# A selective scan fused with a ternary feed-forward layer: the order of work in a period, three buffers for B and C, the ternary pass on GpSimd

**Profiler page.** How to read it: one execution, slowest core, us unless ns; L and a number is a source line. 1 busy time by engine, 2 the same in 40 slices (tenths; PEclk the granted TensorE clock), 3 DMA queues, 4 the chain that set the end, 5 groups by cost and what they waited for, 6 DMA issues and landing times.

```text
span 839.2 us, 7774 instructions
## 1 busy us (share of the span) xinstructions
PE 602.0 (72%) x2260; PEld 231.5 (28%) x2260; DVE 695.8 (83%) x830; ACT 551.6 (66%) x797; POOL 520.8 (62%) x250
## 2 busy tenths in 40 slices
PE   6664647776649595978677785958686868695985
PEld 3211113424225132323132222322222222232442
DVE  3479788988879999989998999898989889857574
ACT  4577854735668776777768585858585857554772
POOL 1027362635445878696878778687878686785531
PEclk9655668777778687887879696979686869596998
DMA  4488842607732111131311111233111111000000
GB/s 96 111 258 277 288 147 62 203 26 207 233 93 71 39 50 36 52 80 50 88 50 39 38 50 27 53 88 94 45 51 38 32 34 36 13 14 0 14 26 26
DMA packets 38457, 67.80 MB, mean 81 GB/s; under 512 B 10848, under 2 KB 13408, under 8 KB 36240
## 3 DMA queue, kind: packets, MB, share of 16 engines
q1 hardware_dynamic: 38416, 67.31, 28.1%
HBM read 46.32 MB, written 4.46 MB: 61 GB/s over the span
## 4 chain that ended last, share of the span: by engine, by line
PE 37%; DVE 33%; ACT 14%; issue 9%; POOL 6%; DMA 1%; DVEq 0%; SPq 0%; ACTq 0%; POOLq 0%
DVE hb L983 13%; PE y_ps L1389 9%; PE ring L1470 8%; DVE dbu_ps L974 8%; PE ring L1410 6%; PE du_ps L1376 5%; PE ring L1348 4%; ACT dA L730 4%; POOL hb L578 2%; PE ring L1324 2%; POOL hb L556 2%; DVE h_max L1137 2%; DVE u L929 2%; POOL h L563 1%; PE ring L1358 1%
## 5 line engine op out<-in xcount | busy, mean ns | idle before, releaser
L578 POOL TENSOR_TENSOR hb<-hb,c_rep 128x2048 f32<-128x2048 f32 x63 | 285.0, 4524 | 92.0 <-DVE hb L983 83.3
L983 DVE TENSOR_TENSOR_SCAN hb<-dA,dbu_ps 128x1024 f32<-128x1024 f32 x128 | 292.1, 2282 | 7.0 <-ACT dA L730 0.3
L974 DVE TENSOR_TENSOR dbu_ps<-du_ps,b_rep 128x1024 f32<-128x1024 f32 x128 | 157.6, 1231 | 18.1 <-issue 5.6
L730 ACT ACTIVATE dA<-dl_rep,a_neg 128x511 f32<-128x511 f32 x252 | 160.4, 710 | 13.3 <-DMA dl_rep<-delta 8.2
L1389 PE MATMUL y_ps<-hb,sel_s 128*32 128x512 f32 x512 | 132.5, 661 | 14.6 <-POOL hb L578 13.1
L1376 PE MATMUL du_ps<-du,sel_q 32*128 32x512 f32 x128 | 84.0, 740 | 73.1 <-DVE dbu_ps L974 73.0
L563 POOL TENSOR_TENSOR h<-h,up_sb 128x1024 f32<-128x1024 f32 x24 | 57.1, 2380 | 70.9 <-ACT up_sb L749 70.9
L1470 PE MATMUL ring<-w3T,hT 128*128 128x512 fp8e4 x256 | 85.1, 507 | 19.0 <-issue 19.0
L1446 PE MATMUL ring<-ident,h 128*128 128x128 f16 x192 | 23.8, 303 | 71.4 <-ACT h L788 71.3
L788 ACT ACTIVATE h<-h,h_sc 128x1024 f32<-128x1024 f32 x24 | 26.2, 1140 | 57.8 <-DVE h_sc L1158 57.8
L556 POOL TENSOR_TENSOR h<-h,g3b 128x1024 f32<-128x1024 f32 x24 | 56.3, 2368 | 8.9 <-ACT work L809 8.5
(11 more groups left out here) (165 smaller groups left out, 981.2 us busy)
## 6 DMA issues: line engine op xcount, KB each, us to landing
dl_rep<-delta SPq DMA_DIRECT2D x252, 64.0 KB, 2.0
h<-in_L_ffn_w_dram SPq DMA_DIRECT2D x8, 1024.0 KB, 7.9
x<-in_L_ffn_w_dram SPq DMA_DIRECT2D x8, 1024.0 KB, 6.0
up_sb<-in_L_ffn_w_dram SPq DMA_DIRECT2D x8, 1024.0 KB, 6.3
xt<-in_x_dram SPq DMA_DIRECT2D x16, 256.0 KB, 4.0
b_rep<-bc_scratch SPq DMA_DIRECT2D x16, 256.0 KB, 4.5
c_rep<-bc_scratch SPq DMA_DIRECT2D x16, 256.0 KB, 5.0
out_dram<-x SPq DMA_DIRECT2D x16, 256.0 KB, 2.0
```

The lines of the kernel that those rows point to most:

```text
L578: g.tensor_tensor(hb[:, s % 4, :, :], hb[:, s % 4, :, :], c_rep[:, :, :], ALU.mult)\
L730: ins = a.activation(dA[:, s % 2, i, 1:L], dl[:, 1:L], ACT.Exp, scale=a_neg[:, s % 16, i:i + 1])
L974: v.tensor_tensor(dbu_ps[:, :, :], du_ps[:, :].unsqueeze(1).to_broadcast([P, 2, L]), b_rep[:, b % 2, 2 * half:2 * half + 2, :], ALU.mult). ...
L983: v.tensor_tensor_scan(hb[:, s % 4, 2 * half:2 * half + 2, :].rearrange("p a l -> p (a l)"), dA[:, s % 2, 2 * half:2 * half + 2, :].rearra ...
```

**Starting point.**

- measured, median of three: 839.81 us (837.37 to 841.45)
- profiled execution, its own time: 840.96 us
- profiled span: 839.2 us
- TensorE busy: 602.0 us, 72%
- VectorE busy: 695.8 us, 83%
- ScalarE busy: 551.6 us, 66%
- GpSimd busy: 520.8 us, 62%
- product with C on GpSimd (L578): 63 of 4524 ns
- scan on VectorE (L983): 128 of 2282 ns
- mean granted TensorE clock: 0.793 of full speed

**Task.**

```python
# x1 = x + tanh(g_xattn) * ssm(ctx, layernorm(x));  out = x1 + tanh(g_ffn) * ffn(layernorm(x1))
x = jnp.einsum('ed,bld->bel', in_proj_w, hidden_states)            # 512 channels, 512 positions, batch 4
xc = causal_depthwise_conv(x, conv_w, 4 taps)
u = jax.nn.silu(xc + conv_b[None, :, None])
x_dbl = jnp.einsum('ke,bel->bkl', x_proj_w, u)
dt_lo, Bm, Cm = x_dbl[:, :16], x_dbl[:, 16:32], x_dbl[:, 32:]
delta = jax.nn.softplus(jnp.einsum('er,brl->bel', dt_proj_w, dt_lo) + dt_proj_b[None, :, None])
A = -jnp.exp(A_log)                                                # 512 x 16
for t in range(512):                                               # a scan over the positions
    state = state * jnp.exp(d_t[..., None] * A) + (d_t * u_t)[..., None] * B_t[:, None, :]
    y_t = jnp.einsum('ben,bn->be', state, C_t)
y = (y + D[None, :, None] * u) * jax.nn.silu(z)                    # z = layernorm(x)

def _linear_bit(x, w, g):                                          # w: 2048 x 512 twice, then 512 x 2048
    xq = round_to_int8_by_row(g * rmsnorm(x))
    s = jnp.mean(jnp.abs(w))
    wq = jnp.round(jnp.tanh(w / (s + EPS))) * jnp.arctanh(s)
    return jnp.einsum('bsd,od->bso', xq, wq)
h = jax.nn.silu(_linear_bit(x, w1, g1)) * _linear_bit(x, w2, g2)
ffn = _linear_bit(h, w3, g3)
```

**Patch.**

- TensorE: the broadcast for the next step is issued inside the down projection, after 4 of its 16 matmuls (q = 2), and between the first gate and the first up product (q = 3), where it stood behind them. In periods 0 to 4 the input projection stands ahead of the broadcast.
- VectorE: the row output stands behind the second input product of the fourth step. From period 5 on the convolution taps stand behind the scan and the second input of q = 1, the gated product behind the maxima, and the first part of the softplus fix (`lost_digits`) behind the second scan.
- ScalarE: `silu_z` and `silu_u` stand ahead of the gate and up evacuations. In q = 0 the exponentials are split in two halves, with the squares and the tap between them.
- GpSimd: `times_up` of the first half moves from q = 3 to the next q = 0, behind `times_c`. The ternary pass `tern` and the series for alpha (`alpha_small`) move here from VectorE.
- B and C share three buffers in turn, where B had two and C one; C of a batch entry is loaded once the last inputs of the entry before are formed, not once its last product with C is.

Left out of the diff below: declarations, the other uses of `b_rep` and `c_rep`, the eight constant columns `odd_inv`, and the signatures `exps(s, halves=range(2))` and `gate_up(ft, c, s_next=None)`.

```diff
--- before
+++ after
@@ -36,6 +36,7 @@
 NT = B * L // P
 LAG_F, LAG_G, LAG_O = ET, ET + 1, ET + 2
 TAIL = KQ - LAG_F
+EARLY = ET + 1
 NB = 4
 XB = 2
 WB = 3
...
@@ -327,6 +330,12 @@
                 return x1[:, 1, :, :]
             return (h, None, up_sb)[j % WB][:, :].rearrange("p (t d) -> p t d", t=4)
 
+        def b_rep(b):
+            return bc_rep[:, 2 * b % 3, :, :]
+
+        def c_rep(b):
+            return bc_rep[:, (2 * b + 1) % 3, :, :]
+
         def hidden(ft):
 
             return h[:, :] if ft < TAIL else hb[:, ft - TAIL, :, :].rearrange("p a l -> p (a l)")
...
@@ -389,17 +398,17 @@
                 sp.dma_start(scratch[b], xdbl[DR:DR + 2 * NS, :]).then_inc(sc_out, 16)
                 sp.wait_ge(sc_out, 16 * (b + 1))
                 if b >= 2:
-                    sp.wait_ge(dbu_done, 32 * (b - 1))
+                    sp.wait_ge(hc_done, 16 * (b - 1))
                 for lo in range(4):
-                    sp.dma_start(b_rep[32 * lo:32 * lo + 32, b % 2, :, :],
+                    sp.dma_start(b_rep(b)[32 * lo:32 * lo + 32, :, :],
                                  scratch[b, NH * lo:NH * (lo + 1), :].partition_broadcast(32))\
                       .then_inc(ld_b[b % 2], 16)
 
             def load_c(b):
                 if b >= 1:
-                    sp.wait_ge(hc_done, 16 * b)
+                    sp.wait_ge(dbu_done, 32 * b)
                 for lo in range(4):
-                    sp.dma_start(c_rep[32 * lo:32 * lo + 32, :, :],
+                    sp.dma_start(c_rep(b)[32 * lo:32 * lo + 32, :, :],
                                  scratch[b, NS + NH * lo:NS + NH * (lo + 1), :].partition_broadcast(32))\
                       .then_inc(ld_c, 16)
 
...
@@ -575,19 +586,38 @@
                 pool.wait_ge(scan_done, 2 * (s + 1))
                 if s % 16 == 0:
                     pool.wait_ge(ld_c, 64 * (s // 16 + 1))
-                g.tensor_tensor(hb[:, s % 4, :, :], hb[:, s % 4, :, :], c_rep[:, :, :], ALU.mult)\
+                g.tensor_tensor(hb[:, s % 4, :, :], hb[:, s % 4, :, :], c_rep(s // 16), ALU.mult)\
                  .then_inc(hc_done, 1)
 
             def first_half_c():
 
                 s = Q * KQ - 1
                 pool.wait_ge(scan_done, 2 * s + 1)
-                g.tensor_tensor(hb[:, s % 4, 0:2, :], hb[:, s % 4, 0:2, :], c_rep[:, 0:2, :], ALU.mult)\
+                g.tensor_tensor(hb[:, s % 4, 0:2, :], hb[:, s % 4, 0:2, :], c_rep(B - 1)[:, 0:2, :], ALU.mult)\
                  .then_inc(hc_first, 1)
 
             def z_rstd(k):
                 pool.wait_ge(zvar, k + 1)
                 g.tensor_tensor(zsc[:, k % 2, 1:2], zsc[:, k % 2, 0:1], half_neg[:, :], ALU.pow).then_inc(zrstd, 1)
+
+            def tern(c):
+
+                pool.wait_ge(*chunk_ld(WCH + c))
+                if c == 0:
+                    pool.wait_ge(w_inv_done, 1)
+                g.tensor_scalar(whole_chunk(c), whole_chunk(c), w_inv[:, c // 4:c // 4 + 1], MAGIC,
+                                ALU.mult, ALU.add).then_inc(w_tern, 1)
+
+            def alpha_small():
+
+                pool.wait_ge(w_mean, 1)
+                link(g.tensor_tensor(at[:, 4, :], wm[:, :], wm[:, :], ALU.mult))
+                link(g.tensor_tensor(at[:, 1, :], at[:, 4, :], odd_inv[:, 7, :], ALU.mult))
+                for j in range(6, -1, -1):
+                    link(g.tensor_tensor(at[:, 1, :], at[:, 1, :], odd_inv[:, j, :], ALU.add))
+                    link(g.tensor_tensor(at[:, 1, :], at[:, 1, :], at[:, 4, :], ALU.mult))
+                link(g.tensor_tensor(at[:, 1, :], at[:, 1, :], ones[:, 0:3], ALU.add))
+                g.tensor_tensor(alpha[:, :], at[:, 1, :], wm[:, :], ALU.mult).then_inc(at_series, 1)
 
             for k in range(KQ):
                 f, gt = k - LAG_F, k - LAG_G
@@ -595,9 +625,12 @@
                     s = Q * k + q
                     if s >= 1:
                         times_c(s - 1)
-                    if q == 3 and f >= 0:
-                        times_up(f, 0)
+                    if TERN_AT <= s < TERN_AT + WCH:
+                        tern(s - TERN_AT)
+                    if s == TERN_AT:
+                        alpha_small()
                     if q == 0 and gt >= 0:
+                        times_up(gt, 0)
                         times_up(gt, 1)
                         h_gain(gt, 0)
                         h_gain(gt, 1)
@@ -611,6 +644,7 @@
                             row_rstd(f)
                             mul_gains(f)
             first_half_c()
+            times_up(TAIL - 1, 0)
             times_up(TAIL - 1, 1)
             h_gain(TAIL - 1, 0)
             row_rstd(TAIL)
...
@@ -726,11 +760,11 @@
                     act.wait_ge(masks, 7)
                 if s >= 2:
                     act.wait_ge(scan_done, 2 * (s - 1))
-                for i in range(NH):
-                    ins = a.activation(dA[:, s % 2, i, 1:L], dl[:, 1:L], ACT.Exp,
-                                       scale=a_neg[:, s % 16, i:i + 1])
-                    if i % 2 == 1:
-                        ins.then_inc(exp_done, 1)
+                for half in halves:
+                    for i in (2 * half, 2 * half + 1):
+                        ins = a.activation(dA[:, s % 2, i, 1:L], dl[:, 1:L], ACT.Exp,
+                                           scale=a_neg[:, s % 16, i:i + 1])
+                    ins.then_inc(exp_done, 1)
 
             def gate_silu(ft, c):
                 job = ("gate", ft, c)
@@ -828,17 +862,19 @@
                             evac_hT(g)
                     if q == 3 and f >= 0:
                         evac_aT(f)
-                    if q == 0 and k + AHEAD < KQ and f >= 0:
+                    if q == 0 and g >= 0:
+                        exps(s + 1, [0])
+                        square_sum(g, 0)
+                        if k < KQ - AHEAD:
+                            tap(k + AHEAD)
+                        square_sum(g, 1)
+                        exps(s + 1, [1])
+                        if et == ET - 1 and b + 1 < B:
+                            xproj_evac(b + 1)
+                    elif s + 1 < Q * KQ:
+                        exps(s + 1)
+                    if q == 0 and g < 0:
                         tap(k + AHEAD)
-                    if s + 1 < Q * KQ:
-                        exps(s + 1)
-                    if q == 0 and g >= 0:
-                        square_sum(g, 0)
-                    if q == 0:
-                        if f < 0:
-                            tap(k + AHEAD)
-                        if g >= 0:
-                            square_sum(g, 1)
                         if et == ET - 1 and b + 1 < B:
                             xproj_evac(b + 1)
                     if q == 1:
@@ -858,15 +894,15 @@
                             a.activation(wT_dst(c, i), wT_src(c, i), ACT.Sign, bias=minus_magic[:, :], saturate=False)\
                              .then_inc(wT_done, 1)
                     if q == 3:
-                        if f >= 0:
-                            for c in range(4):
-                                gate_silu(f, c)
-                                scale_up(f, c)
                         silu_z(k)
                         if k == 0:
                             silu_u(ET)
                         if k + AHEAD < KQ:
                             silu_u(k + AHEAD)
+                        if f >= 0:
+                            for c in range(4):
+                                gate_silu(f, c)
+                                scale_up(f, c)
                         if k + 1 < KQ:
                             a.preload_act_table_set(EXP_LN)
                     for c in abs_chunks(s):
...
@@ -1077,23 +1113,16 @@
                 dve.wait_ge(w_mean, 1)
                 link(v.tensor_scalar(at[:, 0, :], wm[:, :], RMS_EPS, None, ALU.add))
                 link(v.tensor_scalar(at[:, 1, :], at[:, 0, :], 2 * ARTANH_HALF, None, ALU.mult))
-                v.reciprocal(w_inv[:, :], at[:, 1, :])
+                v.reciprocal(w_inv[:, :], at[:, 1, :]).then_inc(w_inv_done, 1)
                 link(v.tensor_scalar(at[:, 2, :], wm[:, :], -1.0, 1.0, ALU.mult, ALU.add))
                 link(v.reciprocal(at[:, 3, :], at[:, 2, :]))
                 v.scalar_tensor_tensor(at[:, 5, :], wm[:, :], 1.0, at[:, 3, :], ALU.add, ALU.mult).then_inc(w_scale, 1)
-                link(v.tensor_tensor(at[:, 4, :], wm[:, :], wm[:, :], ALU.mult))
-
-            def alpha_small():
-
-                link(v.tensor_scalar(at[:, 1, :], at[:, 4, :], 1.0 / 17.0, None, ALU.mult))
-                for odd in (15, 13, 11, 9, 7, 5, 3):
-                    link(v.scalar_tensor_tensor(at[:, 1, :], at[:, 1, :], 1.0 / odd, at[:, 4, :], ALU.add, ALU.mult))
-                link(v.scalar_tensor_tensor(alpha[:, :], at[:, 1, :], 1.0, wm[:, :], ALU.add, ALU.mult))
+
+            def alpha_large():
+
                 link(v.tensor_scalar(at_mask[:, :], wm[:, :], 0.25, None, ALU.is_ge))
-
-            def alpha_large():
-
                 dve.wait_ge(at_ln, 1)
```

(61 more changed lines are left out.)

**After the run.** Faster: a run takes 3.3% less time than it did.

The changed kernel takes 813.58 us (812.6 to 815.38, four runs); the kernel before, beside it, 840.63 us. The ratio is 0.9671, 95% interval 0.9648 to 0.9694: 27 us faster. The forecast was 809 us. The profiled spans are 839.2 and 810.8 us, and the 28.4 us between them fall very unevenly.

| stretch, us | before | after | difference | counted in the prediction |
|---|---|---|---|---|
| up to period 5 | 266.7 | 249.6 | -17.1 | -8 |
| periods 5 to 10 | 264.1 | 261.2 | -2.9 | -16 |
| period 11 to the last scan | 212.5 | 204.1 | -8.4 | -12 |
| behind the last scan | 95.9 | 95.9 | 0 | 0 |

The account below looks back on a forecast made before the run. VectorE was taken to bound the steady periods, the chain through GpSimd the last five. Gains of 16 + 12 + 8 = 36 us, cut to 31 for further waits, gave 809 us, range 790 to 829.

Parts of the forecast that it names:

- the order on GpSimd: Last five periods: putting the product with C ahead of the hidden product's first half takes 2.35 us off each, 12 us.
- the steady periods: Six periods paced by VectorE: removing its four waits gives back at most 2.69 us a period, 16 us.
- the first five periods: Twelve ternary passes leave VectorE, at least 15 us of its time; half counted, 8 us.
- 5 us had been taken off the sum beforehand: Terms sum to 36 us; some would meet the next wait, as TensorE's queue has little to spare, so 31 taken.
- The stated way to the other side: GpSimd needs 9 us or more per ternary pass; twelve steps grow 3 us each, giving 848 us; slower chance 0.08.

**Why the prediction came out near, and which terms did not.**

The changed kernel takes 813.6 us, 27 us less than before; 809 us were forecast. The main cause of the gain is the order on GpSimd, where the product with C now stands ahead of the first half of the hidden product: with the old order put back, the changed kernel is 20 us slower. The total was near partly by luck: of the three terms added up, the steady periods gave 13 us less than forecast and the late ones 4 us less, the first five periods gave 9 us more, and 5 us had been taken off the sum beforehand.

- **Right in its mechanism, and the main cause: the order on GpSimd.** The forecast said that the first half of the hidden product (2.35 us) stood ahead of the product with C (4.5 us) on the chain, and that turning them round gives 12 us in the last five periods. They got 8.4 us shorter, and 7.4 us with this edit alone in the kernel before; VectorE's waits for the state sums in periods 12 to 15, 2.75 to 3.97 us each, are gone in both. With that order alone put back in the changed kernel, the time is 834.2 us (ratio to before 0.991), 20 us slower, which is three quarters of the whole gain. Made alone in the kernel before, the same edit takes 11.4 us off (831.7 us), two fifths of it. It is worth more inside the change, where the early product closes a loop of 44.3 us from one period to the next, through ScalarE's up evacuation, both halves of the product, the gain, the maxima and TensorE's down projection, from period 8 on. How much of the 20 us comes from the broadcast inside that projection is not shown.
- **Wrong: that VectorE's four waits in the steady periods, 2.69 us in each, would give 16 us over periods 5 to 10.** These are the waits for the maximum, the softplus fix, the fourth step's input and the taps. Those periods got 2.9 us shorter in all: the old waits went, but VectorE waited 12.0 us in them after the change and 15.2 us before. The step that failed is the one that counted the broadcast inside the down projection as a gain of 1.05 us a period and left its cost to TensorE out of the sum. The broadcast ran at half of the full clock (2.04 us for two passes instead of 1.12), TensorE waited 0.48 us ahead of it, and in the period that begins at 380.9 us the granted clock stood at 0.50 for all twelve matmuls behind it. Projection and broadcast took 9.6 us there instead of 7.4 (8.3 to 9.6 us in all eleven such periods, 6.2 to 7.5 before), and VectorE paid at the next broadcast, with a wait of 1.61 us. With the broadcast put back behind the projection the kernel takes 798.4 us (ratio 0.948), 16 us less than with it; periods 5 to 10 take 254.2 us instead of 261.2, 9.9 us less than before the change. Some 6 us of the 16 stay away even so; part of them are 4.0 us of waits that are left there. The forecast did say that TensorE had less than a microsecond to spare on this stretch; it didn't ask what the move would do to TensorE.
- **The same step cost more at the taps.** The scan moved ahead of the taps removed their 0.27 us wait and met one of 0.87 us for the decay factors, in each of periods 5 to 15. With the broadcast put back behind the projection, and the scan still ahead of the taps, that wait is left in two of the eleven periods. So it came mostly from the broadcast's place, through ScalarE, and not from the order of scan and taps. What this order is worth by itself was not run.
- **Mis-sized: the first five periods, 8 us forecast.** The profiled run was 17.1 us ahead at period 5. The ternary pass was the only term counted. Put back on VectorE with the series for alpha it costs 3.9 us (818.5 us), about half of the 8. The rest came from a move that the forecast left out: with the input projection behind the broadcast again in these periods, the kernel takes 821.0 us, 6.5 us more. In the profiled runs these two edits put period 5 off by 4.8 and 7.7 us, which leaves 4.6 us of the 17.1 unassigned. Up to that much can be variation: runs whose edits act only from the end of period 4 on differ at period 5 by 0.6 to 4.4 us from the kernel that they change. The three buffers for B and C were never undone by themselves; GpSimd's wait for the second entry's C did not get shorter, 8.45 us before and 10.29 us after.
- **The stated way to the other side did not come up.** It needed 9 us or more for a ternary pass on GpSimd. A pass took 1.97 us there, less than half of the 4.5 us of a product of the same size with two tensors. The Trainium skill, GPSIMD Engine Reference, section "Performance versus the Vector engine", puts a body of one or two operations at 1.03 cycles per element, at 1.2 GHz. As an estimate from that page, 2048 elements come to 1.76 us plus the dispatch; the trace has 1.97 us, and no run here shows what the other 0.2 us are.

**What to carry to other kernels.**

Before a short matmul is moved into a longer run of matmuls so that another engine gets its input sooner, look at the granted clock there and at whether the short matmul would have to wait. After four matmuls it waited 0.5 us in a stretch at half clock and everything behind it came later; set in after eight matmuls, or behind the run, the kernel is 15.5 and 15.8 us faster. Which part of that is the wait and which the clock is not shown. On an engine that works in program order, put work whose input comes late behind work whose input is there: the 4.5 us product with C went ahead of the product for which GpSimd waited 6.4 us on ScalarE. And before waits on the busiest engine are added up to a gain, look for a loop through the other engines that is as long as the period.

**What the runs showed of the hardware.**

- The granted clock of TensorE reached other engines: with the broadcast inside the projection it stood at 0.50 for all 9.6 us of a steady period's projection, and VectorE waited 1.61 us for the next broadcast. With the broadcast behind it the clock had a mean of 0.59 for 3.4 us and was then at 1.00, and VectorE did not wait there. A 512-column matmul started every 0.43 us at the lower level and every 0.22 us at the upper. The Trainium skill, TensorE: Matmul & The Clock Gate, section "Wait — 56ns, not 53.3ns?", gives 426.7 and 215.7 ns for 512 columns at 1.2 and 2.4 GHz, and the trace agrees.
- With the broadcast after eight of the sixteen matmuls, the same code took 6.3 to 6.8 us in one period and 8.6 to 9.1 us in the next, over ten periods. In one of 6.3 us the clock was full after 3.3 us, in one of 9.1 us it was at 0.50 to the end. A timeline of one period would have shown either.
- A ternary pass of 128x2048 on VectorE took 1.28 us nine times and 3.9 us three times before the change. In those three, and in no other, GpSimd was inside its product with C (one ran from 150.12 to 154.63 us, the pass from 151.80 to 155.72). The Trainium skill, GPSIMD Engine Reference, section "Key points", says that the two engines share their SBUF interfaces and contend when VectorE runs in a two-port mode or with two SBUF inputs. The three passes agree with it, though the trace does not show the mode. With the passes put back on VectorE in the changed kernel, three again took 3.9 us, and one took 1.83 us, which began 0.74 us before such a product ended. On GpSimd all twelve took 1.97 to 2.00 us.
